# Recommender attention: a tile's history records by one-hot matmul instead of by an indirect gather

### Which function is being tuned?

```python
u_emb, i_emb = user_W[user_id], item_W[item_id]           # batch 1024, 64 wide
c_emb, d_emb = cat_W[item_category], dur_W[item_dur_bkt]  # 16 and 8 wide
hist = hist_W[history_seq]                                # [1024, 200, 64]
tb = jnp.broadcast_to(i_emb[:, None, :], hist.shape)
feat = jnp.concatenate([hist, tb, hist * tb, hist - tb], axis=-1)
h = jax.nn.relu(feat @ aW0 + ab0)                         # 256 to 64
h = jax.nn.relu(h @ aW1 + ab1)                            # 64 to 32
scores = (h @ aW2 + ab2)[..., 0]
scores = jnp.where(history_seq == 0, -1e9, scores)
w = jax.nn.softmax(scores, axis=-1)
pooled = jnp.einsum('bl,bld->bd', w, hist)
x = jnp.concatenate([u_emb, i_emb, c_emb, d_emb, user_dense, item_dense, pooled], axis=-1)
h = jax.nn.relu(x @ mW0 + mb0)
h = jax.nn.relu(h @ mW1 + mb1)
return jax.nn.sigmoid((h @ mW2 + mb2)[..., 0])
```

### Which lines change?

The histories, already in SBUF by input row, are converted once by ACT to negated floats beside the features. The one-hot products that bring a tile's features bring its 200 history entries too (361 columns instead of 162), ACT copies them to SBUF, and DVE makes its keys from them by four other operations. For the first two tiles the records alone come by one-hot products ahead of the loop, and DVE makes the first tile's keys from PSUM. The sums move from one PSUM bank to the bank of the scores, so the scores' next products wait until ACT has taken the sums. The first eight indices are handed to POOL as soon as they are found, and an ACT instruction loads a table early.

```diff
--- before.py
+++ after.py
...
         ids_clamped = sb("ids_clamped", [P, 2, TILES], U32)
         history = sb("history", [P, TILES, HISTORY], I32)
-        record = sb("record", [P, HISTORY], I32)
+        record = sb("record", [P, TILES + AHEAD, HISTORY])
+        wraps = sb("wraps", [P, HISTORY])
+        is_zero = sb("is_zero", [P, HISTORY])
         wrapped = sb("wrapped", [P, HISTORY])
...
-        features = sb("features", [P, TILES, F_DIM])
+        features = sb("features", [P, TILES, F_DIM + HISTORY])
...
-        p_features = p_misc2[:, 2 * P + 32:2 * P + 32 + F_DIM]
+        p_features = p_score[:, SLOTS * UNIT:SLOTS * UNIT + F_DIM + HISTORY]
...
+        p_records = [p_features[:, F_DIM:], p_e[:, 0:HISTORY]]
         p_items = [p_T, p_h0]
...
                     bass.IndirectOffsetOnAxis(ap=ids_clamped[:, 0, t:t + 1], axis=0),
                 ).then_inc(items_landed, 16)
 
-            def gather_record(slot):
-                pool.indirect_dma_start(
-                    record[:, :], None, history_seq,
-                    bass.IndirectOffsetOnAxis(ap=record_rows[:, slot:slot + 1], axis=0),
-                ).then_inc(record_landed, 16)
-
             def gather(unit, columns, index, semaphore):
...
             pool.wait_ge(needed_ready, 1)
-            pool.wait_ge(row_ready, 1)
-            gather_record(0)
-            pool.wait_ge(row_ready, 2)
-            pool.wait_ge(record_taken, 1)
-            gather_record(1)
             with pool.Fori(0, TILES) as t:
                 columns = own_columns_of(pool, t)
                 for v in range(WHOLE):
-                    pool.wait_ge(index_ready[v], t + 1)
                     pool.wait_ge(block_pooled[v], t + 1)
-                    pool.sem_inc(pool_passed, 1)
                     for s in range(SLOTS):
+                        pool.wait_ge(index_first_ready if (v, s) == (0, 0) else index_ready[v], t + 1)
+                        pool.sem_inc(pool_passed, 1)
                         gather(v * SLOTS + s, range(UNIT), index_head[:, v, s * UNIT:(s + 1) * UNIT], landed[v][s])
 
                 def gather_columns(start):
...
-                with pool.If(t < TILES - AHEAD):
-                    pool.wait_ge(row_ready, t + (AHEAD + 1))
-                    pool.wait_ge(record_taken, t + AHEAD)
-                    pool.sem_inc(pool_passed, 1)
-                    gather_record(0)
 
         @block.scalar
...
             act.wait_ge(cleared, 1)
+            nc.scalar.activation(neg_mbias2[:, :], sign_bias[:, :], ACT.Sign)
             act.wait_ge(history_loaded, 16)
...
+            nc.scalar.activation(features[:, :, F_DIM:], history[:, :, :], ACT.Copy, scale=-1.0).then_inc(history_copied, 1)
...
+            act.wait_ge(records_summed, 2)
+            nc.scalar.activation(record[:, 1, :], p_records[1], ACT.Copy).then_inc(record_copied, 1)
...
+                if not isinstance(u, int):
+                    nc.scalar.activation(record[:, bass.ds(u, 1), :], p_features[:, F_DIM:].unsqueeze(1), ACT.Copy).then_inc(record_copied, 1)
                 nc.scalar.activation(x_now[:, 0:2 * D].rearrange("p (n d) -> p n d", n=2),
                                      p_features[:, 0:D].unsqueeze(1).broadcast_to([P, 2, D]), ACT.Copy)
-                nc.scalar.activation(x_now[:, 2 * D:], p_features[:, D:], ACT.Copy).then_inc(x_taken, 1)
+                nc.scalar.activation(x_now[:, 2 * D:], p_features[:, D:F_DIM], ACT.Copy).then_inc(x_taken, 1)
...
 
-            pe.wait_ge(places_ready, 1)
+            pe.wait_ge(history_copied, 1)
             for slot in range(AHEAD):
-                pe.wait_ge(row_marked, slot + 1)
                 for j in range(TILES):
-                    last = nc.tensor.matmul(p_row[slot], row_one_hot[:, slot, j, :], features[:, j, F_SMALL + ROW:F_SMALL + ROW + 1],
+                    if slot == 0 and j == 0:
+                        pe.wait_ge(first_marked, 1)
+                    elif j == (HALF if slot == 0 else 0):
+                        pe.wait_ge(row_marked, slot + 1)
+                    last = nc.tensor.matmul(p_records[slot], row_one_hot[:, slot, j, :], features[:, j, F_DIM:],
                                             start=j == 0, stop=j == TILES - 1)
-                last.then_inc(row_found, 1)
-            pe.wait_ge(first_summed, 1)
-            nc.tensor.matmul(p_m0[0:1, 0:TILES], ones[:, 0:1], first_counts[:, :], start=True, stop=True).then_inc(row_found, 1)
+                last.then_inc(records_summed, 1)
+                if slot == 0:
+                    pe.wait_ge(first_summed, 1)
+                    nc.tensor.matmul(p_m0[0:1, 0:TILES], ones[:, 0:1], first_counts[:, :], start=True, stop=True).then_inc(needed_summed, 1)
 
             pe.wait_ge(items_landed, 16 * TILES)
...
+            def pe_unit(t, g, s, unit, rows_landed, count, scores_free=None):
...
+                if scores_free is not None:
+                    scores_free()
...
-                    last = nc.tensor.matmul(p_features, row_one_hot[:, slot, j, :], features[:, j, :],
+                    last = nc.tensor.matmul(p_features[:, 0:width], row_one_hot[:, slot, j, :], features[:, j, 0:width],
...
-            def prepare_features(t):
+            def prepare_features(t, g):
                 with pe.If(t < TILES - AHEAD):
-                    pe.wait_ge(z_ready, t + 1)
-                    pe.wait_ge(cd_copied, t + AHEAD)
-                    sum_features(t + AHEAD, t + AHEAD, 0)
-
-            def prepare_xT(t):
+                    pe.wait_ge(scored[1], g + 1)
+                    sum_features(t + AHEAD, t + AHEAD, 0, F_DIM + HISTORY)
+
+            def take_scores_back(t):
                 with pe.If(t < TILES - AHEAD):
                     pe.wait_ge(x_taken, t + (AHEAD + 1))
                     pe.sem_inc(pe_passed, 1)
+
+            def prepare_xT(t):
                 transpose_pool(t)
                 with pe.If(t < TILES - AHEAD):
                     transpose_x(t + AHEAD)
...
             pe.wait_ge(last_scores_ready, 1)
-            pe.wait_ge(row_ready, AHEAD)
             pe.wait_ge(needed_ready, 1)
-            sum_features(0, 0, 0)
+            sum_features(0, 0, 0, F_DIM)
             transpose_x(0)
             pe.wait_ge(x_taken, 1)
...
+                            pe_unit(t, before + v, s, v * SLOTS + s, landed[v][s], whole,
+                                    (lambda: take_scores_back(t)) if (v, s) == (0, 1) else None)
                         else:
                             pe_unit(t, before + v, s, v * SLOTS + s, rows_ready[s], t + 1)
+                        if (v, s) == (0, 0):
+                            prepare_features(t, before)
                         if (v, s) in steps:
                             steps[v, s](t)
...
-                                        rank_in[:, slot, :].unsqueeze(2).broadcast_to(place_by_row),
-                                        ALU.is_equal).then_inc(row_marked, 1)
-
+
+            def mark_places(slot, places_here, marked):
+                half = [P, places_here.stop - places_here.start, P]
+                nc.vector.tensor_tensor(row_one_hot[:, slot, places_here, :], across[:, :].unsqueeze(1).broadcast_to(half),
+                                        rank_in[:, slot, places_here].unsqueeze(2).broadcast_to(half),
+                                        ALU.is_equal).then_inc(marked, 1)
+
+            mark_places(0, slice(0, HALF), first_marked)
+            mark_places(0, slice(HALF, TILES), row_marked)
             nc.vector.scalar_tensor_tensor(out=first_rows[:, :, :], in0=rank_in[:, 0:TILES, :], scalar=0.0,
                                            in1=counts[:, :].unsqueeze(1).broadcast_to([P, TILES, TILES]),
                                            op0=ALU.is_equal, op1=ALU.mult).then_inc(rank_step, 1)
             dve.wait_ge(rank_step, 4)
             nc.vector.tensor_reduce(first_counts[:, :], first_rows[:, :, :], op=ALU.add, axis=AX.X).then_inc(first_summed, 1)
-            for slot in range(AHEAD):
-                dve.wait_ge(row_found, slot + 1)
-                nc.vector.tensor_copy(record_rows[:, slot:slot + 1], p_row[slot]).then_inc(row_ready, 1)
-            dve.wait_ge(row_found, AHEAD + 1)
-            nc.vector.tensor_copy(own_most[:, :], p_m0[0:1, 0:TILES])
-            nc.vector.tensor_scalar(needed[:, 1:TILES + 1], p_m0[0:1, 0:TILES], float(LEAST), None, ALU.max).then_inc(needed_ready, 1)
-            dve.wait_ge(needed_ready, 1)
-            nc.vector.memset(xT_hi[X_HI // 32 * 32:CD_AT, :], 0.0).then_inc(cleared, 1)
+            mark_places(1, slice(0, TILES), row_marked)
+
+            def put_needed():
+                dve.wait_ge(needed_summed, 1)
+                nc.vector.tensor_copy(own_most[:, :], p_m0[0:1, 0:TILES])
+                nc.vector.tensor_scalar(needed[:, 1:TILES + 1], p_m0[0:1, 0:TILES], float(LEAST), None, ALU.max).then_inc(needed_ready, 1)
 
             KEY_STEPS = 4
...
-            def make_keys(u):
-
```

(107 more changed lines are left out.)

1 line of the change is left out of this document (removed).

### What did one profiled run look like?

The page is one execution under the profiler, slowest core; times in us unless marked ns, Lnnn a source line. Parts: engine busy times, 40 slices in busy tenths (PEclk is TensorE's granted clock), DMA queues, the critical chain, the costliest instruction groups (busy, mean ns, idle before and its releaser), DMA issues.

```text
span 572.6 us, 8221 instructions
## 1 busy us (share of the span) xinstructions
PE 460.5 (80%) x1705; PEld 256.2 (45%) x1706; DVE 310.6 (54%) x1022; ACT 171.1 (30%) x412; POOL 401.4 (70%) x440
## 2 busy tenths in 40 slices
PE   1427899868989988997889969959686977897985
PEld 1415555424445445543545435525343433443544
DVE  7453477724563647765674656745545544633342
ACT  3101244311432324433323323423332223322331
POOL 7547767777777777777777777777777777777700
PEclk9999999968695789999878997989889578967595
DMA  6911111241111111111111111111111111111100
GB/s 85 60 27 27 28 24 27 28 33 29 26 28 26 32 27 27 27 31 29 26 28 31 28 27 27 27 31 29 26 27 32 28 26 27 27 27 28 25 4 1
DMA packets 20436, 16.43 MB, mean 29 GB/s; under 512 B 12877, under 2 KB 13505, under 8 KB 20385
## 3 DMA queue, kind: packets, MB, share of 16 engines
q0 software_dynamic: 13632, 14.41, 16.3%
q1 hardware_dynamic: 6321, 1.56, 1.4%
q10 hardware_dynamic: 432, 0.01, 0.0%
HBM read 15.95 MB, written 0.00 MB: 28 GB/s over the span
## 4 chain that ended last, share of the span: by engine, by line
POOL 33%; PE 24%; issue 22%; DVE 10%; ACT 4%; DMA 3%; DVEq 2%; POOLq 1%; SPq 0%; ACTq 0%
POOL hist L489 33%; PE p_h L799 3%; PE p_h L773 3%; PE p_h L804 3%; PE p_score L780 3%; PE p_h L806 2%; DVE weighted L1241 2%; DMA hist<-in_L_rec_hist_W,index_head 2%; PE p_T L792 1%; DVE pooled L1245 1%; PE p_misc L835 1%; PE p_misc L732 1%; DVE top L1127 1%; DVE unsorted L1130 1%; PE p_misc L815 1%
## 5 line engine op out<-in xcount | busy, mean ns | idle before, releaser
L489 POOL DMA_INDIRECT hist<-in_L_rec_hist_W,index_head x398 | 376.4, 946 | 125.0 <-issue 119.8
L1267 DVE TENSOR_TENSOR productT<-p_T,itemT 128x512 f32<-128x512 f32 x56 | 38.7, 692 | 107.3 <-ACT histT L603 75.9
L773 PE MATMUL p_h<-h,w 128*64 128x512 f32 x114 | 74.2, 738 | 18.0 <-ACT h L608 17.7
L780 PEld LDWEIGHTS p_score<-w,h 64*128 64x128 f32 x456 | 65.9, 215 | 42.2 <-issue 23.8
L792 PE MATMUL p_T<-identity,hist 128*128 128x128 f32 x224 | 41.0, 314 | 44.3 <-DMA hist<-in_L_rec_hist_W,index_head 27.7
L799 PE MATMUL p_h<-itemT,w_item 64*128 x112 | 73.6, 741 | 0.0
L804 PE MATMUL p_h<-histT,w_hist 128*128 128x512 f32 x112 | 73.5, 742 | 0.0
L806 PE MATMUL p_h<-productT,w_product 128*128 128x512 f32 x112 | 68.0, 694 | 6.4 <-DVE productT L1267 6.3
L780 PE MATMUL p_score<-w,h 64*128 64x2 f32 x456 | 64.9, 261 | 1.0 <-ACT h L587 0.8
L1241 DVE TENSOR_TENSOR weighted<-hist,p_e 128x512 f32<-128x512 f32 x57 | 60.8, 1067 | 0.0
L792 PEld LDWEIGHTS p_T<-identity,hist 128*128 128x128 f32 x224 | 30.2, 161 | 61.4 <-issue 47.2
(11 more groups left out here) (168 smaller groups left out, 456.0 us busy)
## 6 DMA issues: line engine op xcount, KB each, us to landing
hist<-in_L_rec_hist_W,index_head POOLq DMA_INDIRECT x398, 2.5
history<-in_r_history_seq SPq DMA_DIRECT2D x1, 800.0 KB, 5.0
features<-in_L_rec_user_W,ids_clamped POOLq DMA_INDIRECT x8
features<-in_L_rec_item_W,ids_clamped POOLq DMA_INDIRECT x8, 6.8
mw<-in_L_rec_mW SPq DMA_DIRECT2D x1, 128.0 KB
record<-in_r_history_seq,record_rows POOLq DMA_INDIRECT x8
features<-in_r_user_dense SPq DMA_DIRECT2D x1, 100.0 KB
mw_item<-in_L_rec_mW SPq DMA_DIRECT2D x1, 64.0 KB
```

Source lines behind the costliest of these rows:

```text
L489: pool.indirect_dma_start(hist[:, unit, k, :], None, hist_W, bass.IndirectOffsetOnAxis(ap=index[:, k:k + 1], axis=0),).then_inc(semaphore, 16)
L773: nc.tensor.matmul(p_h1[0:2 * A1, :], w1[:, :], h0[:, s, :], start=True, stop=True).then_inc(layer1_done[s], 1)
L780: last = nc.tensor.matmul(p_score[:, s * UNIT + 2 * k:s * UNIT + 2 * k + 2], h1[:, s, k * P:(k + 1) * P], w2[:, :], start=True, stop=True)
L1267: nc.vector.tensor_tensor(productT[:, s, :].rearrange("p (k b) -> p k b", k=HALF), p_T[:, :].rearrange("p (k b) -> p k b", k=HALF), itemT[ ...
```

### How long did it take before?

| what | before |
|---|---|
| time, median of 3 runs (lowest to highest) | 577.45 us (575.61 to 587.2) |
| the profiled execution's own time | 574.39 us |
| its span in the trace | 572.6 us |
| mean granted TensorE clock | 0.864 of full speed |
| busy: PE / POOL / DVE / ACT | 460.5 / 401.4 / 310.6 / 171.1 us |
| indirect gathers of `hist` on POOL | 398, 946 ns each |
| indirect gathers of `record` on POOL | 8, 946 ns each |
| first unit of the loop starts on PE, last gather starts on POOL | 66.2 us, 542.38 us |

### What did the forecast say?

From about 36 us on GpSimd (POOL), issuing gathers at 1.25 us each, was taken to bound the kernel. 7.5 us from the loop and some 5 us from the prologue, about 12 us, gave 566 us, range 557 to 576 us.

### What happened to the run time?

New time over old: 0.9724, so faster.

The kernel went from a median of 576.53 us (575.49 to 587.2, 4 runs) to 562.06 us (560.73 to 564.79, 4 runs): ratio 0.9724, 95% interval [0.9665, 0.9783], so about 14.5 us or 2.8% faster. Without the one execution of 587.2 us the median of before is 575.61 us, and the gain 13.6 us. The profiled execution after took 564.79 us (span 563.0 us), 9.6 us under that of before (574.39 us, span 572.6 us); it was the slowest of the four after.

The account below looks back on a forecast made before the run.

Parts of the forecast that it names:

- 7.5 us from the loop: In the loop: six record gathers leave GpSimd's row of gathers, 6 x 1.25 = 7.5 us.
- about 5 us from the prologue: Ahead of the loop: VectorE makes keys before items land, so TensorE's chain and GpSimd's wait end some 5 us sooner.
- GpSimd would start its table gathers near 27 us: In the prologue: a chain of row numbers, gather and keys falls away; first history gather was at 36.0 us.
- its wait for the first finished tile: At GpSimd's 2.7 us wait: it stands still longer there, so most of the earlier start is not kept.
- The wider products: TensorE, six tiles: 2.9 us more each, 17 us, up to twice at half clock; perhaps one or two us lost.
- The rival that the prediction named: Six tiles: TensorE ends last, GpSimd stands still, gain used up, about 576 us; chance 0.47 for within 2%.
- TensorE's 44 us of waits for gathered rows: In the loop: these waits mostly take in the wider products; 12 us of them go away with earlier gathers.

### Why was the prediction right?

The prediction was 566 us (557 to 576), from a gain of about 12 us: 7.5 us from the loop and about 5 us from the prologue, the part ahead of the loop. The kernel took 562.06 us against 576.53 us, ratio 0.9724 [0.9665, 0.9783].

The main cause of the gain is that GpSimd's row of indirect gathers, which sets the end, became six gathers shorter. With six unused gathers put back into the loop of the changed kernel it took 570.66 us instead of 562.06 to 563.85 us. The stretch from GpSimd's one real wait to its last gather was 463.84 and 463.34 us in the two kernels that have these gathers, and 455.79 to 457.25 us in the six that do not; the means differ by 7.2 us (463.6 - 456.4). The prediction's term was 6 x 1.25 = 7.5 us, so this step held. A record of 800 bytes per partition takes the same place in the row as a table row of 256 bytes: 0.95 us and 0.30 us of issue.

The second cause is the prologue. The prediction said that GpSimd would start its table gathers near 27 us instead of 36 us, that most of this would be lost in its wait for the first finished tile, and that about 5 us would be kept, by which the prologue's chain on TensorE ends sooner. The start came at 26.0 us, and the wait grew from 2.71 to 9.86 us. With the start alone held back by eight gathers the kernel took 564.14 us and the wait ended as early as ever (74.45 us), so the early start itself gives nothing. With TensorE's chain alone held back, by three comparisons that VectorE makes before it copies the transposed items, the wait ended 2.7 us later and the last gather came 2.9 us later than in the changed kernel of the same session. With the prologue of before put back alone the wait ended at 79.12 us and the kernel took 569.04 us. That this chain starts sooner because VectorE makes its keys first is seen at that copy, after the change and then before:

```profile
31.52 0.68 DVE L1173 COPY histT<-p_T 64x512 f32<-64x512 f32 x1 [1.81 <-PE p_T L737]
...
43.41 4.63 PE L814 MATMUL p_score<-features,row_one_hot 128*128 128x161 f32 x16 [0.71 <-DVEq L1195]
...
50.86 3.38 PE L814 MATMUL p_score<-features,row_one_hot 128*128 128x161 f32 x16
```

```profile
36.37 0.67 DVE L1162 COPY histT<-p_T 64x512 f32<-64x512 f32 x1
...
48.21 3.90 PE L815 MATMUL p_misc<-features,row_one_hot 128*128 128x162 f32 x16 [0.84 <-DVEq L1184]
```

The copy came 4.85 us sooner, and from it to the first of the sums that put a tile's features in their places it took 11.9 us after and 11.8 us before.

The size of this term was too large by the traces. The wait ended at 74.45 to 76.18 us in four traces of the new prologue with the wide products (mean 75.2 us), and at 78.54 and 79.12 us with the old one (mean 78.8 us): 3.6 us kept, and 2.95 us in the first trace after, not 5. The lead was there at first: the first sum of features began at 43.41 us instead of 48.21 us, 4.8 us sooner. But from that to the first unit of the loop it took 20.4 us (43.41 to 63.79 us) instead of 18.0 us (48.21 to 66.24 us). In the first 9 us of this stretch the granted clock was half; the first sum took 4.63 us after and 3.90 us before, the second 3.38 us and 2.37 us. Busy times and granted clock by stretch, after the change and then before:

```profile
28.00:43.00 15.00, 7.93 (x26) 3.85 (x26) 8.24 (x33) 2.05 (x4) 11.34 (x13) 0.53 0.23 32
43.00:52.00 9.00, 7.08 (x27) 6.73 (x28) 1.75 (x10) 1.55 (x6) 6.83 (x8) 0.50 0.14 28
52.00:64.00 12.00, 9.02 (x65) 7.66 (x65) 4.62 (x9) 2.09 (x8) 8.98 (x10) 0.96 0.14 27
```

```profile
31.00:48.00 17.00, 7.17 (x24) 3.19 (x22) 10.19 (x44) 2.05 (x4) 10.17 (x11) 1.00 0.12 24
48.00:56.00 8.00, 6.29 (x35) 6.10 (x36) 2.10 (x10) 1.55 (x6) 5.87 (x8) 1.00 0.14 26
```

The columns are the stretch, its length, the busy time of PE, PEld, DVE, ACT and POOL, the granted clock, the DMA share and GB/s. Where the clock came back sooner (0.74 of full in 43 to 52 us, with GpSimd's start held back) the second sum took 2.35 us, the way to the first unit 18.1 us, and the wait ended at 74.45 us. The times do not settle the size of this term: holding the chain back cost 1.7 us by the medians, and putting back the whole prologue of before 7.0 us against the changed kernel, or 4.9 us against the kernel with GpSimd's start held back, which ran in the same session.

The wider products were sized rightly: 17 us more of them were predicted, 17.4 us were measured, and they cost nothing. With the products narrow again the kernel took 562.36 us. The rival that the prediction named, that TensorE becomes the engine that ends last and GpSimd stands still for finished tiles, did not come: behind its first wait GpSimd stood still for finished tiles for only 1.2 us in all (11.1 - 9.9). How the wider products are absorbed was not quite foreseen. The prediction put them into TensorE's 44 us of waits for gathered rows, of which it thought that 12 us would go away; those waits stayed at 45.3 us. Instead TensorE waited less for ScalarE inside the units, and its other products took less time. The four groups of 512-column products after the change, and the first of them before:

```profile
L770 PE MATMUL p_h<-h,w 128*64 128x512 f32 x114 | 71.6, 715 | 6.7 <-ACT h L598 6.5
L796 PE MATMUL p_h<-itemT,w_item 64*128 x112 | 70.3, 710 | 0.0
L803 PE MATMUL p_h<-histT,w_hist 128*128 128x512 f32 x112 | 69.7, 707 | 0.0
...
L805 PE MATMUL p_h<-productT,w_product 128*128 128x512 f32 x112 | 65.2, 667 | 7.5 <-DVE productT L1278 7.5
```

```profile
L773 PE MATMUL p_h<-h,w 128*64 128x512 f32 x114 | 74.2, 738 | 18.0 <-ACT h L608 17.7
```

The wait for ScalarE ahead of the first group was 17.7 us before, 6.5 us after, and 14.7 us with the products narrow again, so most of its fall goes with the wider products. The four groups sum to 276.8 us after; before, they summed to 289.3 us (74.2, 73.6, 73.5 and 68.0 us). More than half of this fall does not go with the wider products: with the products narrow again the four groups took 282.6 us, and in the five other traces with wide products 278.2 to 282.2 us.

One thing stays open. The traces show 10.8 us of gain (7.2 + 3.6), which is 1.9% of 576.53 us; the medians show 14.5 us, and 17.8 us when both kernels ran again later (581.68 and 563.85 us). No term of the prediction covers the difference, so it is no merit of the prediction that the gain came out above its 12 us and not below. From the last gather to the end the eight traces have 28.5 to 33.8 us. The 33.8 us go with the lowest granted clock there (0.65, against 0.73 to 0.78 in the others) and with an execution that was itself long (570.46 us, with TensorE's chain held back; the other three of that kernel took 563.25 to 565.99 us); the other seven show no pattern. Executions of the kernel before spread over 574.91 to 583.28 us in the later sessions. None of the longer ones was traced, so where the rest arose was not seen.

### What carries over to other kernels?

Where one engine issues without a pause, each instruction taken out of its row is worth nearly its full pitch, the time from one start to the next (here 7.2 us for six gathers at 1.25 us), and work moved to an engine that follows it can be free while that engine still waits (here 17.4 us of products). An earlier start of the bounding engine is worth only as much as the next thing that it must wait for comes earlier too: read which wait ends last behind the start before counting it. Where single times scatter by some microseconds, the start of the bounding engine's last instruction tells kernels apart better than the end does: here the stretch up to it repeated within 1.5 us over six kernels, and the time behind it varied by 5.3 us.

### What did the runs show of the hardware that was not expected?

TensorE ran at half speed behind waits. In the trace of the changed kernel the loop's products fell to half speed ten times, to 1.68 to 1.97 us for a pair of 512 columns instead of 1.07 us, and each time TensorE had just waited, for 2.70 to 5.17 us. The length of the wait alone does not decide it: before the change they fell behind a wait of 1.70 us, and not behind one of 2.19 us. After a wait of 3.84 us for gathered rows, a unit near the end of the changed kernel ran at a granted clock of 0.50, and the pair of 512-column products that takes 1.07 us at full clock took 1.97 us. The timeline of TensorE, and the two stretches:

```profile
521.59 1.08 PE L789 MATMUL p_T<-identity,hist 128*128 128x128 f32 x4 [3.84 <-DMA hist<-in_L_rec_hist_W,index_head]
522.61 1.97 PE L770 MATMUL p_h<-h,w 128*64 128x512 f32 x2
...
540.82 1.07 PE L770 MATMUL p_h<-h,w 128*64 128x512 f32 x2
```

```profile
521.60:531.00 9.40, 9.40 (x20) 4.86 (x21) 2.91 (x11) 1.82 (x4) 7.27 (x8) 0.50 0.14 27
541.00:547.00 6.00, 5.13 (x17) 2.14 (x17) 3.24 (x11) 2.50 (x5) 0.00 (x0) 1.00 0.00 1
```

The 0.50 is the lower of the clock's two levels, 1.2 of 2.4 GHz. The Trainium skill (TensorE: Matmul & The Clock Gate, section "HAM oscillation — how this bites in real kernels") says that a wait for a DMA between bursts of matmuls, where it is long enough, makes the next burst begin at the lower clock. This trace agrees, with the 0.50 behind the 3.84 us. That added work on a waiting engine pays for part of itself in this way is not shown. With 17.4 us more of products TensorE was busy 2.5 us longer than before the change, but 9.0 us longer than with the products narrow again, and the four groups of 512-column products took 282.6 us with the narrow products, 276.8 to 282.2 us with the wide ones.

The granted clock of the profile does not tell everything. Before the change it reads 1.00 from 31 to 48 us, yet a pair of 512-column products at 42.76 us took 1.97 us, as long as its like at 38.10 us after the change, where the granted clock was 0.53. Why was not tried.
